# Dense experts of a transformer layer: the gate as one number per query, applied behind the second product

## Chip, cores and metric

One core of one Trainium2 chip runs the whole program in one launch. The metric is the device time of that launch in microseconds (us), the median of several runs. Engines are named as the profile names them: PE (TensorE), PEld (its weight loads), DVE (VectorE), ACT (ScalarE), POOL (GpSimd), SP (the queue that issues most DMAs).

## The reference, cut to what matters

The program is two decoder layers over 16 sequences of 128 tokens and 256 channels. Of its parts only the second one concerns us: a set of eight dense experts behind the first attention, followed by a layer norm.

```
h    = relu(einsum('edi,bsi->bsed', proj_in, x))       # 8 experts, 256 -> 512
o    = einsum('eid,bsed->bsei', proj_out, h)           # 512 -> 256
gate = einsum('bks,bkse->bse', weights, one_hot(ensembles, 8))
y    = einsum('bsei,bse->bsi', o, gate)
x2   = layernorm(x1 + y)
```

`weights` (`ctx_512`) and `ensembles` (`itok`, numbers 0 to 7) have the shape 16 x 128 keys x 128 queries. For a query and an expert the gate is the sum of the weights of the keys whose number is that expert. Every token goes through every expert; the gate is a factor, and it is never negative.

## The kernel before, in words

`program` runs eight stages one behind the other, with a barrier between them; the stage here is `experts0` (L799 to L1040), between `attention(CAUSAL)` and `attention(SCALED)`. `acc` holds all 2048 tokens by token (16 tiles of 128 x 256) and is loaded with x1; `xTh` and `xTl` hold their transpose, split into a high part rounded to fp32r and the low rest. Weights are split likewise by POOL (`split`, L852 to L860, a cast and a subtraction of 128 x 1024 for each of two matrices and each expert), into two sets of buffers, so that the next expert is split while this one is in use. Each product is three matmuls: high by high, low by high, high by low.

The loop runs over 8 experts and, in each, over 4 groups of 512 tokens: 32 steps, numbered m, written as a loop of 4 rounds with 8 steps each. One step is:

- PE, `first` (L880): four chunks of 128 hidden channels x 512 tokens, six matmuls each, into PSUM banks 4 and 5 in turn. A chunk may start when DVE has read the chunk two before it (L886).
- PE, `gates` (L874): a plain fp32 matmul of a 128 x 128 matrix of ones with `masked`, which sums over the keys (they lie on the partitions) and puts the sum on all partitions, in bank 6. ACT copies it to `gateB` (`keep_gates`, L931).
- PE, `second` (L894): 48 matmuls of 256 columns into banks 0 to 3, of the step before. So the order on PE is first(m), gates(m+1), second(m-1); at the end of a round second(7) follows second(6) directly.
- DVE, per step: `mask` (L952), which writes `masked` = weight where the number equals the expert's, 128 x 512; four `gated` (L959), `hidden` = max(z, 0) x gateB from PSUM into one of two buffers; ACT rounds each to `hidh` (L947); four `low` (L966), `hidl` = hidden - hidh, both inputs in SBUF; two `add` of 128 x 512 (L970) of the step two before. At the end of a round DVE waits for second(7) and adds steps 6 and 7 (L1030).

Everything is ordered by semaphores that count; the constants `..._C` are credits given at the start. Behind the loop DVE waits for all adds (L1033) and then does the layer norm, group by group: `statistics` (L980), a power on POOL (L870), `normalise` (L990). SP stores each group when it is normalised (L845 to L847), waits for the stores, and the next stage loads its first tile.

```
pe.wait_ge(e_tmp, m * HC + (c - 1 + TMP_C))                                   # L886: two banks
pe.matmul(bank[6][:], ones[:], masked[i % 2][:], start=True, stop=True)       # L878
dve.scalar_tensor_tensor(hidden[c % 2][:], bank[4 + c % 2][:], 0.0, gateB[i % 2][:], ALU.max, ALU.mult)
dve.tensor_tensor(hidl[i % 2][:, c, :], hidden[c % 2][:], hidh[i % 2][:, c, :].bitcast(F32), ALU.subtract)
```

Of the kernel before, what the change touches and what calls it, by code (L numbers as in the profile page):

```python
# [88 lines left out]
def program(nc, t, out):  # L89
    ctx = ExitStack()  # L90
    with ctx:
# [113 lines left out]
        e_gate_made = sem("e_gate_made")  # L205
# [3 lines left out]
        e_gate_kept = sem("e_gate_kept")  # L209
# [3 lines left out]
        e_number = sem("e_number")  # L213
        e_masked = sem("e_masked")
        e_tmp = sem("e_tmp")
# [6 lines left out]
        e_rstd = sem("e_rstd")  # L222

# [74 lines left out]
        with nc.Block() as block:  # L298
# [16 lines left out]
            def _(pool):  # L315
# [9 lines left out]
                for s_, credit in ((x_stored[0], 16), (x_stored[1], 16), (t_y, 14), (e_o_made, 2), (e_gate_made, 2), (e_gate_kept, 1),  # L325
                                   (e_tmp, 2), (e_lo, 2), (e_acc, 8), (e_wlo, 2),
                                   (f_xres, 1), (f_xT_made, KT), (f_res, GB), (f_done, GB), (f_stored, 16), (f_xT_kept, 1), (f_wB_kept, 1),
                                   (f_silu, 1), (f_lo, 1), (f_hid, 3), (f_o_made, 2), (f_logit_made, 1), (f_wB_made, 1), (f_exp, 1)):
                    pool.sem_inc(s_, credit)
# [466 lines left out]
        Y_C, O_C, GATE_C, KEPT_C, TMP_C, LO_C, ACC_C, WLO_C = 14, 2, 2, 1, 2, 2, 8, 2  # L796
        STEP = 2 * NGR

        def experts0(ctxs, itok, w_raw):  # L799
# [28 lines left out]
            with nc.Block() as block:  # L828
# [44 lines left out]
                def _(pe):  # L873
                    def gates(m, i):  # L874

                        pe.wait_ge(e_masked, m + 1)
                        pe.wait_ge(e_gate_kept, m + 1)
                        pe.matmul(bank[6][:], ones[:], masked[i % 2][:], start=True, stop=True).then_inc(e_gate_made, 1)  # L878

                    def first(m, e, i):  # L880
# [13 lines left out]
                    def second(m, e, i):  # L894
# [5 lines left out]
                        pe.wait_ge(e_acc, m * 2 + (ACC_C - 2))  # L900
# [17 lines left out]
                    gates(0, 0)  # L918
# [11 lines left out]
                def _(act):  # L930
                    def keep_gates(m, i):  # L931
                        act.wait_ge(e_gate_made, m + (1 + GATE_C))
                        act.wait_ge(e_tmp, m * HC + (TMP_C - HC))
                        act.copy(gateB[i % 2][:], bank[6][:]).then_inc(e_gate_kept, 1)

# [3 lines left out]
                    act.wait_ge(e_gate_made, 1 + GATE_C)  # L939
                    act.copy(gateB[0][:], bank[6][:]).then_inc(e_gate_kept, 1)  # L940
                    with act.Fori(0, E // 2) as j:
                        for i in range(STEP):
                            m = j * STEP + i
                            act.wait_ge(e_o_made, m + (O_C - 1))
                            for c in range(HC):
                                act.wait_ge(e_tmp, m * HC + (c + 1 + TMP_C))
                                act.copy(hidh[i % 2][:, c, :], hidden[c % 2][:]).then_inc(e_hi, 1)  # L947
                            keep_gates(m + 1, i + 1)

                @block.vector  # L950
                def _(dve):
                    def mask(m, i):  # L952

                        u, g = i // NGR % 2, i % NGR
                        dve.wait_ge(e_gate_made, m + (GATE_C - 1))
                        dve.scalar_tensor_tensor(masked[i % 2][:], itokf[:, cols(g)], number[u][:], ctxs[:, cols(g)],
                                                 ALU.is_equal, ALU.mult).then_inc(e_masked, 1)

                    def gated(m, i, c):  # L959

                        dve.wait_ge(e_z_made, m * HC + (c + 1))
                        dve.wait_ge(e_lo, m * HC + (c - 1 + LO_C))
                        dve.scalar_tensor_tensor(hidden[c % 2][:], bank[4 + c % 2][:], 0.0, gateB[i % 2][:],  # L963
                                                 ALU.max, ALU.mult).then_inc(e_tmp, 1)
# [5 lines left out]
                    def add(m, i, h):  # L970

                        if h == 0:
                            dve.wait_ge(e_o_made, m + (1 + O_C))
                            dve.wait_ge(e_acc, m * 2 + (ACC_C - 6))
                        b = i % NGR * GB + 2 * h
                        dve.tensor_tensor(flat(acc[:, b:b + 2, :]), flat(acc[:, b:b + 2, :]), bank[2 * (i % 2) + h][:], ALU.add).then_inc(e_acc, 1)
# [18 lines left out]

                    for u in range(2):
# [4 lines left out]
                    mask(0, 0)  # L1001
# [4 lines left out]
                    with dve.Fori(0, E // 2) as j:  # L1006
                        for i in range(STEP):
                            m = j * STEP + i
                            if (i + 1) % NGR == 0:
                                dve.wait_ge(e_number, j * 2 + ((i + 1) // NGR + 1))  # L1010
                            mask(m + 1, i + 1)
                            dve.wait_ge(e_gate_kept, m + (1 + KEPT_C))
                            dve.wait_ge(e_o_made, m + (O_C - 1))
                            gated(m, i, 0)
                            gated(m, i, 1)
                            low(m, i, 0)
                            if i >= 2:
                                add(j * STEP + (i - 2), i - 2, 0)
                            gated(m, i, 2)
                            low(m, i, 1)  # L1020
                            if i >= 2:
                                add(j * STEP + (i - 2), i - 2, 1)
                            gated(m, i, 3)
                            low(m, i, 2)
                            low(m, i, 3)
                            if i % NGR == 2:

                                dve.wait_ge(e_masked, m + 2)
                                dve.tensor_scalar(number[i // NGR][:], number[i // NGR][:], 2.0, None, ALU.add).then_inc(e_number, 1)
# [657 lines left out]
        with ExitStack() as scope:  # L1687
# [4 lines left out]
                                       (ctxs[:].rearrange("p (b n) -> p b n", b=NB), t["ctx"].rearrange("b p n -> p b n")),  # L1692
                                       (itok[:].rearrange("p (b n) -> p b n", b=NB), t["itok"].rearrange("b p n -> p b n"))])
# [19 lines left out]
def host_layout(inputs):  # L1713
# [32 lines left out]
    def shared_in(w):  # L1746
# [18 lines left out]
        "x": g["x"], "ctx": g["ctx_512"], "itok": g["itok_BxS2xS_0_7"],  # L1765
# [23 lines left out]
```

## Time and profile before

| | |
|---|---|
| median of 3 runs | 1821.77 us (1817.76, 1821.77, 1822.12) |
| span of the profiled execution | 1813.6 us |
| its own time | not marked; one of the three, 4.2 to 8.5 us above the span |
| mean granted clock of TensorE over the span | 0.932 |
| stage of the dense experts: first to last matmul of the loop | 237.69 to 646.46 us |
| TensorE, VectorE, ScalarE busy | 85%, 71%, 44% of the span |

A granted clock of 1.00 is 2.4 GHz and 0.50 is 1.2 GHz; a value between them is a mixture of both in that stretch. The records of matmuls overlap, since a matmul is entered before the one ahead of it has drained: what a matmul costs is read from the distance of the starts, not from its duration. Of VectorE, too, instructions that follow closely start a little before the record of the one before ends. "Idle before" and "waits" name the instruction whose end released the engine.

### The profile page before, as it was taken

Reading aid. Unit: us, or ns where it says so; the run is one execution under the profiler, and the core shown is the slowest. Engines: PE = TensorE matmul, PEld = TensorE weight load, DVE = VectorE, ACT = ScalarE, POOL = GpSimd, SP = SyncE. Lnnn points to the kernel's source line nnn. Section 1 sums busy time; section 2 is a strip of 40 time slices with the busy share of each in tenths; the row PEclk is TensorE's granted clock in tenths of the full one; section 3 lists DMA queues with packets and bytes.
Section 4 is the critical chain, followed back from the end, with each engine's and each line's share of the span. In section 5 each row is a group of like instructions: output and inputs, shape, how many; then the busy total and the mean of one; then the engine's idle time right before and its main releaser. Section 6 shows DMA issues by size and latency. Waiting matters only on the chain. (4 is left out here: it accounts for less than half of the span.)

```text
span 1813.6 us, 33083 instructions
## 1 busy us (share of the span) xinstructions
PE 1539.9 (85%) x9908; PEld 1151.8 (64%) x9909; DVE 1291.2 (71%) x2573; ACT 803.2 (44%) x2108; POOL 401.0 (22%) x474
## 2 busy tenths in 40 slices
PE   6999789999999949999636776699988999388997
PEld 4666578787887836666433444366656776277786
DVE  5888766566556558888525899599977999655554
ACT  4676532122212217777312222477756777133332
POOL 1212131111011022223232455212212222510000
PEclk9999999999999979999857889799998999689999
DMA  4200020000000045000143332000003100000000
GB/s 168 78 23 23 18 91 24 23 12 25 10 23 12 0 156 231 24 17 21 34 159 108 103 103 76 15 19 23 20 18 117 30 29 21 21 12 24 23 0 24
DMA packets 58953, 88.72 MB, mean 49 GB/s; under 512 B 9662, under 2 KB 45375, under 8 KB 58112
## 3 DMA queue, kind: packets, MB, share of 16 engines
q1 hardware_dynamic: 55008, 75.41, 12.8%
q0 software_dynamic: 3872, 12.41, 1.8%
q8 instruction: 37, 0.61, 0.1%
q14 instruction: 36, 0.29, 0.0%
HBM read 62.81 MB, written 25.90 MB: 49 GB/s over the span
## 5 line engine op out<-in xcount | busy, mean ns | idle before, releaser
L547 ACT ACTIVATE probs<-bank,negmax 128x128 f32<-128x128 f32 x1024 | 289.1, 386 | 80.9 <-DVE negmax L705 76.0
L947 ACT CAST hid_high<-hidden 128x512 fp32r<-128x512 f32 x128 | 79.4, 621 | 304.8 <-DVE hidden L963 304.8
L745 POOL TENSOR_TENSOR qlow<-qk,qhigh 128x512 fp32r<-128x512 f32 x64 | 85.1, 1330 | 541.2 <-ACT qhigh L591 541.2
L705 DVE TENSOR_REDUCE negmax<-bank 128x4 f32<-128x512 f32 x256 | 172.1, 686 | 19.5 <-PE bank L521 17.9
L701 DVE COPY probsT<-bank 128x512 f32<-128x512 f32 x256 | 169.7, 686 | 14.4 <-PE bank L421 12.3
L963 DVE SCALAR_TENSOR_TENSOR hidden<-bank,gateB 128x512 f32<-128x512 f32 x128 | 87.7, 688 | 125.1 <-PE bank L891 124.0
L905 PE MATMUL bank<-wb_high,hid_high 128*128 128x256 f32 x512 | 155.9, 305 | 0.0
L421 PE MATMUL bank<-ident,probs 128*128 128x128 f32 x1024 | 150.3, 280 | 0.0
L907 PE MATMUL bank<-wb_high,hid_low 128*128 128x256 f32 x512 | 145.0, 283 | 0.0
L906 PE MATMUL bank<-wb_low,hid_high 128*128 128x256 f32 x512 | 144.8, 283 | 0.0
L520 PE MATMUL bank<-kdiag,qhT 128*128 128x512 f32 x256 | 132.5, 518 | 2.6 <-ACT probs L547 2.2
L421 PEld LDWEIGHTS bank<-ident,probs 128*128 128x128 f32 x1024 | 111.5, 141 | 25.4 <-issue 20.8
L889 PE MATMUL bank<-xT_high,wa_high 128*128 128x512 f32 x256 | 105.8, 413 | 12.5 <-DVE hidden L963 11.2
L968 DVE TENSOR_TENSOR hid_low<-hidden,hid_high 128x512 fp32r<-128x512 f32 x128 | 103.2, 808 | 2.9
L890 PE MATMUL bank<-xT_low,wa_high 128*128 128x512 f32 x256 | 102.7, 401 | 0.0
L905 PEld LDWEIGHTS bank<-wb_high,hid_high 128*128 128x128 f32 x512 | 98.2, 192 | 6.7 <-issue 6.7
L891 PE MATMUL bank<-xT_high,wa_low 128*128 128x512 f32 x256 | 102.4, 400 | 0.0
L906 PEld LDWEIGHTS bank<-wb_low,hid_high 128*128 128x128 f32 x512 | 98.1, 192 | 6.7 <-issue 6.7
L536 PE MATMUL bank<-probsT,v 128*32 128x128 f32 x2048 | 99.4, 283 | 3.3 <-DVE probsT L701 1.2
L521 PE MATMUL bank<-kdiag,qlT 128*128 128x512 f32 x256 | 101.7, 397 | 0.0
L536 PEld LDWEIGHTS bank<-probsT,v 128*32 128x32 f32 x2048 | 43.1, 108 | 90.0 <-issue 63.9
L475 PE MATMUL bank<-wqkv,xT 128*128 128x512 f32 x192 | 97.5, 633 | 2.8 <-ACT xT L571 2.8
(265 smaller groups left out, 3620.9 us busy)
## 6 DMA issues: line engine op xcount, KB each, us to landing
x_dram<-xo SPq DMA_DIRECT2D x48, 128.0 KB, 1.7
x<-x_dram SPq DMA_DIRECT2D x48, 128.0 KB, 2.0
routed_dram<-fill POOLq DMA_DIRECT2D x1, 5934.0 KB, 25.8
t_row<-routed_dram SPq DMA_DIRECT2D x23, 258.0 KB, 2.7
t_b<-in_b SPq DMA_DIRECT2D x23, 256.0 KB, 3.1
w_raw<-in_wa SPq DMA_DIRECT2D x8, 512.0 KB, 3.2
w_raw<-in_wb SPq DMA_DIRECT2D x8, 512.0 KB, 3.2
wa<-in_wa SPq DMA_DIRECT2D x1, 4096.0 KB, 18.2
```

The lines of the kernel that those rows point to most:

```text
L421: ins = pe.transpose(dst[:, k * P:(k + 1) * P], src_of(k), ident[:])
L520: pe.matmul(s[:], qhT[:, g, :], kdiag[:, g], start=stage != CAUSAL, stop=False)
L536: ins = pe.matmul(OTB[HP * r:HP * (r + 1), g * P:(g + 1) * P], v[c.p][:, HG * g + r, :], probsT[g % 2][:, r, :], start=True, stop=True, sk ...
L547: ins = act.activation(probs[g][:, r, :], SB[g % 2][:, r * P:(r + 1) * P], ACT.Exp, bias=negmax[:, g, r:r + 1])
L701: dve.tensor_copy(probsT[g % 2][:].rearrange("p r q -> p (r q)"), PTB[g % 2][:]).then_inc(probsT_kept, 1)
L705: dve.tensor_reduce(negmax[:, g, :], SB[g % 2][:].rearrange("p (r k) -> p r k", r=HG), AX.X, ALU.max, negate=True).then_inc(max_kept, 1)
L889: pe.matmul(z[:], wah[u][:, k, w], xTh[:, k, cols(g)], start=k == 0, stop=False)
L890: pe.matmul(z[:], wah[u][:, k, w], xTl[:, k, cols(g)], start=False, stop=False)
L905: pe.matmul(o, hidh[i % 2][:, c, w], wbh[u][:, c, :], start=c == 0, stop=False)
L906: pe.matmul(o, hidh[i % 2][:, c, w], wbl[u][:, c, :], start=False, stop=False)
L907: ins = pe.matmul(o, hidl[i % 2][:, c, w], wbh[u][:, c, :], start=False, stop=c == HC - 1)
L968: dve.tensor_tensor(hidl[i % 2][:, c, :], hidden[c % 2][:], hidh[i % 2][:, c, :].bitcast(F32), ALU.subtract).then_inc(e_lo, 1)
```

## The change

The two inputs are given transposed, so that in SBUF the queries lie on the partitions and the keys along the free axis. The matmul with ones, its bank, ACT's copy of it, `gateB` and `hidden` go. DVE sums `masked` over the keys (`weigh`) into `gate`, one number per query. The hidden values are no longer multiplied by the gate: ACT rounds max(z, 0) straight from PSUM, DVE subtracts that from max(z, 0), read from PSUM too, and the gate multiplies the expert's output in `add`. PE has four banks, 4 to 7, for the chunks. The last two of the eight experts are written out as the last round, and the layer norm of a group stands behind the last add of that group.

```diff
-            masked = [sb(f"masked_{i}", [P, GB * P]) for i in range(2)]
-            gateB = [sb(f"gateB_{i}", [P, GB * P]) for i in range(2)]
-            hidden = [sb(f"hidden_{i}", [P, GB * P]) for i in range(2)]
+            masked = sb("masked", [P, GB * P])
+            gate = sb("gate", [P, STEP, GB])
...
@@ tensor
-                    def gates(m, i):
-
-                        pe.wait_ge(e_masked, m + 1)
-                        pe.wait_ge(e_gate_kept, m + 1)
-                        pe.matmul(bank[6][:], ones[:], masked[i % 2][:], start=True, stop=True).then_inc(e_gate_made, 1)
-
                     def first(m, e, i):
...
-                            z = bank[4 + c % 2]
-                            pe.wait_ge(e_tmp, m * HC + (c - 1 + TMP_C))
+                            z = bank[4 + c]
+                            pe.wait_ge(e_lo, m * HC + (c - 3 + LO_C))
...
-                            gates(m + 1, i + 1)
@@ scalar
-                                act.wait_ge(e_tmp, m * HC + (c + 1 + TMP_C))
-                                act.copy(hidh[i % 2][:, c, :], hidden[c % 2][:]).then_inc(e_hi, 1)
-                            keep_gates(m + 1, i + 1)
+                                act.wait_ge(e_z_made, m * HC + (c + 1))
+                                act.activation(hidh[i % 2][:, c, :], bank[4 + c][:], ACT.Relu).then_inc(e_hi, 1)
@@ vector
+                    def mask(m, e, i):
+
+                        u, g = i // NGR, i % NGR
+                        if g == 0:
+                            dve.wait_ge(e_number, e + 2)
+                        dve.wait_ge(e_gate, m + 1)
+                        dve.scalar_tensor_tensor(masked[:], itokf[:, cols(g)], number[u][:], ctxs[:, cols(g)],
                                                  ALU.is_equal, ALU.mult).then_inc(e_masked, 1)
+                    def weigh(m, i):
+                        dve.wait_ge(e_masked, m + 1)
+                        dve.tensor_reduce(gate[:, i, :], masked[:].rearrange("p (b k) -> p b k", b=GB), AX.X, ALU.add).then_inc(e_gate, 1)
+
+                    def add(m, i, half):
+
+                        if half == 0:
+                            dve.wait_ge(e_gate, m + 2)
+                            dve.wait_ge(e_o_made, m + (1 + O_C))
+                            dve.wait_ge(e_acc, m * GB + (ACC_C - 3 * GB))
+                        for b in range(2 * half, 2 * half + 2):
+                            to = acc[:, i % NGR * GB + b, :]
+                            dve.scalar_tensor_tensor(to, bank[2 * (i % 2) + half][:, (b % 2) * D:(b % 2 + 1) * D], gate[:, i, b:b + 1], to,
+                                                     ALU.mult, ALU.add).then_inc(e_acc, 1)
 
                     def low(m, i, c):
                         dve.wait_ge(e_hi, m * HC + (c + 1))
-                        dve.tensor_tensor(hidl[i % 2][:, c, :], hidden[c % 2][:], hidh[i % 2][:, c, :].bitcast(F32), ALU.subtract).then_inc(e_lo, 1)
+                        dve.scalar_tensor_tensor(hidl[i % 2][:, c, :], bank[4 + c][:], 0.0, hidh[i % 2][:, c, :].bitcast(F32),
+                                                 ALU.max, ALU.subtract).then_inc(e_lo, 1)
...
+                    def step(j, i):
+                        m, e = j * STEP + i, j * 2 + i // NGR
+                        mask(m, e, i)
+                        dve.wait_ge(e_o_made, m + (O_C - 1))
+                        low(m, i, 0)
+                        weigh(m, i)
+                        low(m, i, 1)
+                        if i >= 2:
+                            add(m - 2, i - 2, 0)
+                        low(m, i, 2)
+                        if i >= 2:
+                            add(m - 2, i - 2, 1)
+                        low(m, i, 3)
...
-                    with dve.Fori(0, E // 2) as j:
+                    with dve.Fori(0, E // 2 - 1) as j:
                         for i in range(STEP):
+                            step(j, i)
                         for i in (STEP - 2, STEP - 1):
                             for h in range(2):
                                 add(j * STEP + i, i, h)
-                    dve.wait_ge(e_acc, E * NGR * 2 + ACC_C)
-                    for g in range(NGR):
-                        statistics(g)
-                        if g:
-                            normalise(g - 1)
-                    normalise(NGR - 1)
+                    for i in range(STEP):
+                        step(E // 2 - 1, i)
+                        if i - 2 >= NGR:
+                            dve.wait_ge(e_acc, (E * NGR - STEP + i - 1) * GB + ACC_C)
+                            statistics(i - 2 - NGR)
+                            normalise(i - 2 - NGR)
+                    for i in (STEP - 2, STEP - 1):
+                        for h in range(2):
+                            add((E // 2 - 1) * STEP + i, i, h)
+                        dve.wait_ge(e_acc, (E * NGR - STEP + i + 1) * GB + ACC_C)
+                        statistics(i - NGR)
+                        normalise(i - NGR)
```

The input `ctx` stays beside the new `ctx_by_query` and `itok_by_query`, since a later stage reads it. The loads of both in `attention(CAUSAL)` keep their shapes and sizes.

## Rows read from the trace of the kernel before

**Rows 1.** The page: span, and the busy time of TensorE (PE) and VectorE (DVE).
```profile
span 1813.6 us, 33083 instructions
PE 1539.9 (85%) x9908; PEld 1151.8 (64%) x9909; DVE 1291.2 (71%) x2573; ACT 803.2 (44%) x2108; POOL 401.0 (22%) x474
```

**Rows 2.** Waits of TensorE, 237 to 652 us: us, times, longest.
```profile
PE bank L889 <- DVE hidden L963: 11.2, 6, 3.2
```

**Rows 3.** Timeline of TensorE over one step: start us, us, engine, line.
```profile
270.48 0.40 PE L889 MATMUL bank<-xT_high,wa_high 128*128 128x512 f32 x1
...
276.09 1.02 PE L878 MATMUL bank<-masked,ones 128*128 128x512 f32 x2
276.55 0.68 PE L905 MATMUL bank<-wb_high,hid_high 128*128 128x256 f32 x1
...
282.58 0.28 PE L907 MATMUL bank<-wb_high,hid_low 128*128 128x256 f32 x1
282.70 0.40 PE L889 MATMUL bank<-xT_high,wa_high 128*128 128x512 f32 x1
```

**Rows 4.** Timeline of TensorE: first matmul of the loop over the experts.
```profile
237.69 0.50 PE L889 MATMUL bank<-xT_high,wa_high 128*128 128x512 f32 x1 [1.32 <-DVE xT_low L1004]
```

**Rows 5.** Windows: us, then busy us of PE, PEld, DVE, ACT, POOL; granted clock, DMA.
```profile
260.00:330.00 70.00, 70.00 (x425) 60.76 (x424) 44.08 (x67) 17.82 (x30) 7.20 (x4) 1.00 0.05 16
340.00:360.00 20.00, 16.79 (x80) 13.26 (x79) 14.89 (x18) 5.91 (x10) 5.56 (x3) 0.91 0.16 52
```

**Rows 6.** Groups of VectorE by line: out<-in, count, busy us, mean ns, idle before.
```profile
L968 DVE TENSOR_TENSOR hid_low<-hidden,hid_high 128x512 fp32r<-128x512 f32 x128 | 103.2, 808 | 2.9
L963 DVE SCALAR_TENSOR_TENSOR hidden<-bank,gateB 128x512 f32<-128x512 f32 x128 | 87.7, 688 | 125.1 <-PE bank L891 124.0
L705 DVE TENSOR_REDUCE negmax<-bank 128x4 f32<-128x512 f32 x256 | 172.1, 686 | 19.5 <-PE bank L521 17.9 <-issue 0.5
L712 DVE TENSOR_TENSOR y<-bank,xb 128x256 f32<-128x256 f32 x64 | 26.7, 417 | 10.2 <-PE bank L507 10.0
```

**Rows 7.** Group of ScalarE by line: a split of 128x512 from PSUM.
```profile
L938 ACT CAST xT_high<-bank 128x512 fp32r<-128x512 f32 x8 | 4.4, 592 | 13.4 <-PE bank L916 13.4
```

**Rows 8.** Timelines: a mask of an earlier step; three engines behind the loop head at 542.98.
```profile
255.07 0.74 DVE L956 SCALAR_TENSOR_TENSOR masked<-itok,number,ctxs 128x512 f32<-128x512 f32 x1
...
542.98 0.40 PE L889 MATMUL bank<-xT_high,wa_high 128*128 128x512 f32 x1
...
543.28 1.28 DVE L976 TENSOR_TENSOR acc<-acc,bank 128x512 f32<-128x512 f32 x2 [4.47 <-PE bank L907]
544.48 2.90 DVE L956 SCALAR_TENSOR_TENSOR masked<-itok,number,ctxs 128x512 f32<-128x512 f32 x1
...
544.46 2.37 POOL L860 TENSOR_TENSOR wa_low<-w_raw,wa_high 128x1024 fp32r<-128x1024 f32 x1
...
548.03 0.73 PE L889 MATMUL bank<-xT_high,wa_high 128*128 128x512 f32 x1 [2.08 <-DVE hidden L963]
```

**Rows 9.** Timeline of the end of the stage and the next stage's first matmul.
```profile
646.18 0.28 PE L907 MATMUL bank<-wb_high,hid_low 128*128 128x256 f32 x1
646.59 1.28 DVE L976 TENSOR_TENSOR acc<-acc,bank 128x512 f32<-128x512 f32 x2 [4.47 <-PE bank L907]
647.91 1.41 DVE L982 BATCH_NORM_STATS2 stg<-acc 128x6 f32<-128x256 f32 x4
...
649.76 0.17 DVE L988 TENSOR_SCALAR varg<-mvg 128x4 f32<-128x4 f32 x1
...
658.19 2.83 DVE L993 TENSOR_SCALAR acc<-acc,mvg,rstdg 128x256 f32<-128x256 f32 x8
658.36 1.24 POOL L870 TENSOR_TENSOR rstdg<-varg,minus_half 128x4 f32<-128x4 f32 x1 [1.97 <-DVE varg L988]
...
666.68 0.69 PE L421 MATMUL bank<-ident,x 128*128 128x128 f32 x2 [20.22 <-DMA x<-x_dram]
```

**Rows 10.** Group of ScalarE by line: a load of its function table.
```profile
L1571 ACT ACT_TABLE_LOAD x4 | 5.1, 1283 | 12.4 <-PE bank L1501 12.3
```

More of the change, by code:

```diff
@@ L222, in program @@
         e_rstd = sem("e_rstd")
+        e_masked = sem("e_masked")
+        e_gate = sem("e_gate")
+        e_number = sem("e_number")
         r_loaded = [sem(f"r_loaded_{g}") for g in range(NGR)]
@@ L323, in _ @@
                 pool.wait_ge(init, 6)
-                for s_, credit in ((x_stored[0], 16), (x_stored[1], 16), (t_y, 14), (e_o_made, 2), (e_gate_made, 2), (e_gate_kept, 1),
-                                   (e_tmp, 2), (e_lo, 2), (e_acc, 8), (e_wlo, 2),
+                for s_, credit in ((x_stored[0], 16), (x_stored[1], 16), (t_y, 14), (e_o_made, 2),
+                                   (e_lo, 4), (e_acc, 16), (e_gate, 1), (e_wlo, 2),
                                    (f_xres, 1), (f_xT_made, KT), (f_res, GB), (f_done, GB), (f_stored, 16), (f_xT_kept, 1), (f_wB_kept, 1),
@@ L795, in program @@
         R_ONEHOT, R_DIFF = 12, 13
-        Y_C, O_C, GATE_C, KEPT_C, TMP_C, LO_C, ACC_C, WLO_C = 14, 2, 2, 1, 2, 2, 8, 2
+        Y_C, O_C, LO_C, ACC_C, WLO_C = 14, 2, 4, 16, 2
         STEP = 2 * NGR
@@ L899, in second @@
                         pe.wait_ge(e_lo, m * HC + (HC + LO_C))
-                        pe.wait_ge(e_acc, m * 2 + (ACC_C - 2))
+                        pe.wait_ge(e_acc, m * GB + (ACC_C - GB))
                         for b in range(GB):
@@ L930, in _ @@
                 def _(act):
[L931 to L934, printed above, removed]
                     for n in range(KT * NGR):
@@ L938, in _ @@
                         act.copy(xTh[:, n % KT, cols(n // KT)], bank[n % 4][:]).then_inc(e_xTh, 1)
-                    act.wait_ge(e_gate_made, 1 + GATE_C)
-                    act.copy(gateB[0][:], bank[6][:]).then_inc(e_gate_kept, 1)
                     with act.Fori(0, E // 2) as j:
@@ L959, in gated @@
[L959 to L964, printed above, removed]
+                    def mask(m, e, i):
[4 more added lines that the diff above has]
+                        dve.scalar_tensor_tensor(masked[:], itokf[:, cols(g)], number[u][:], ctxs[:, cols(g)],
+                                                 ALU.is_equal, ALU.mult).then_inc(e_masked, 1)
@@ L966, in low @@
                     def low(m, i, c):
                         dve.wait_ge(e_hi, m * HC + (c + 1))
-                        dve.tensor_tensor(hidl[i % 2][:, c, :], hidden[c % 2][:], hidh[i % 2][:, c, :].bitcast(F32), ALU.subtract).then_inc(e_lo, 1)
[L970 to L976, printed above, removed]
+                        dve.scalar_tensor_tensor(hidl[i % 2][:, c, :], bank[4 + c][:], 0.0, hidh[i % 2][:, c, :].bitcast(F32),
+                                                 ALU.max, ALU.subtract).then_inc(e_lo, 1)
@@ L994, in normalise @@
                                               ALU.subtract, ALU.mult).then_inc(e_done, 1)
+                    def step(j, i):
[11 more added lines that the diff above has]
+                        low(m, i, 3)
+                        if i % NGR == NGR - 1:
+                            dve.tensor_scalar(number[i // NGR][:], number[i // NGR][:], 2.0, None, ALU.add).then_inc(e_number, 1)
                     for u in range(2):
@@ L1000, in _ @@
                     dve.wait_ge(e_number, 2)
-                    mask(0, 0)
                     for n in range(KT * NGR):
@@ L1005, in _ @@
                                           ALU.subtract).then_inc(e_xTl, 1)
-                    with dve.Fori(0, E // 2) as j:
+                    with dve.Fori(0, E // 2 - 1) as j:
                         for i in range(STEP):
[L1008 to L1029, printed above, removed]
+                            step(j, i)
                         for i in (STEP - 2, STEP - 1):
```

16 lines of the change are left out of this document (3 added, 13 removed).

## The prediction

> **What bounds the kernel now.** The page [rows 1] says only that PE is the busiest engine; the share is a mean over eight stages, so the change has to be read in its own stage, from 237.69 us [rows 4] to 646.46 us, the end of the last matmul [rows 9]: 408.8 us for 32 steps. The timeline of PE over one step [rows 3] comes next. `first` starts at 270.48, the matmul with ones at 276.09, `second` at 276.55, the next `first` at 282.70. A step is 12.22 us without a pause, so PE is the bound here. 32 such steps are 391.0 us; 17.7 us are left over. The list of waits gives 11.2 us of them, all of PE for `hidden` [rows 2]. The windows add a part: behind a loop head the granted clock is 0.91 over 20 us, in a stretch that runs through it is 1.00 [rows 5]. There are three such heads inside the stage, all with 0.91; PE had paused there, up to 3.2 us [rows 2], and the clock was at its lower level for a while behind it. Of 20 us at 0.91 1.8 us are lost, three times 5.4 us. The last 1.1 us are loop heads and the first step.
>
> Behind the stage the timeline [rows 9] shows a tail in which PE does nothing: adds from 646.59, then four groups of statistics and normalising, the last ending at 661.02, store and load, the next matmul at 666.68.
>
> **The matmul with ones** goes from every step. Its price is read from starts, not from its record: 276.55 - 276.09 = 0.46 us up to `second`, and `second` takes 6.15 us where its 48 matmuls, 0.12 us apart (282.58 to 282.70), make 5.76: another 0.39. Together 0.85 us, 32 times: **27.2 us**, all on the path. The loop's steps become 11.37 us, 363.8 us in all. The 33rd one, ahead of the loop, hides behind the split of xT; so does the first mask. ACT loses its copies, which nobody waited for.
>
> **The waits for `hidden` and the clock behind them.** The cause is in the timeline behind a loop head [rows 8]: DVE first adds two halves (543.28, 1.28 us), then `mask` takes 2.90 us instead of the 0.74 of an earlier one, because POOL's subtraction runs from 544.46; only then comes the `gated` that frees one of two banks, and PE has waited 2.08 us by 548.03. `low` suffers in the same way: mean 808 ns, where `gated`, which has one input in PSUM, has a mean of 688 [rows 6]. After the change PE has four banks, so at a loop head the whole next `first` needs nothing of DVE; the one behind it needs bank 4 some 5.8 us after the head. DVE by then: 0.3 us of latency, four adds of 128x256 (see below, 1.5 us), `mask`, held by POOL to 4.4 us after the head as in these rows (547.38), then one `low`, 0.69: free at 5.0 to 5.1 us. 0.7 us of slack, and 1 us or more at the next three chunks, which need theirs every 1.4 us while DVE has at most 1.4 us of work between them. `low` now reads PSUM and one tile of SBUF, the kinds of inputs of `gated`, so I count no hold for it. I take **16.6 us** (11.2 + 5.4) as gone and keep the 1.1 us. Behind the change nothing of DVE is late; what ends PE's idling is PE itself.
>
> **What DVE has to do in a step.** mask 0.74, weigh 0.69 (`tensor_reduce` of 128x512: 686 ns), four `low` at 0.69 (price of `gated`), four adds of 128x256 at 0.42 (the nearest row is a sum of PSUM and SBUF of that size, 417 ns) [rows 6]: 5.9 us of 11.37. ACT rounds from PSUM in 0.59 [rows 7], four times 2.4 us. Both have room, so these costs are nothing on the path; without that cover (PE under 5.9 us a step) they would be all of it. The new waits: `weigh` and `low` wait in turn with work between them, `add` waits for a `second` two steps old, and behind each only DVE's own queue waits. The update of the expert number is one tiny operation an expert, as before. An add with a factor per partition from PSUM is in no row: below, 0.35 us (four small instructions in 1.41 us in the tail) [rows 9], above, 0.69 of a whole 512-wide operation; 0.42 is taken as the nearest shape. In the loop all three are covered; in the tail four of them cost 1.4 to 2.8 us; 1.5 is taken, as starts there lie closer than durations.
> By the Trainium skill ("Perfetto Trace Analysis", Optimizing Scalar/DVE Operations) an access of DVE costs some 60 ns on SBUF and 125 ns on PSUM, which speaks against moving `low`'s source and cutting the adds: by it, an estimate, 0.5 us more of DVE work a step, covered, and 0.13 to 0.25 us at the end of the tail.
>
> **ACT's function.** Relu is in no row. If it has its own table, a load costs 1.28 us [rows 10]: one at the first step, covered by the spare banks, and one ahead of the next stage's first tanh, on the path. Bounds 0 and 1.3 us; I take 0, as the rounding copies between Exp and tanh needed none. The Trainium skill ("ScalarE: Activation LUTs", Table sets) lists exp, tanh and relu in one set.
>
> **The layer norm in the last expert.** Groups 0 and 1 have 4.7 us each (statistics 2.0: 647.91 to 649.93; power 1.24 and latency; normalising 1.4) [rows 9]. DVE's 5.9 us and this are 10.6, under 11.37: covered. Group 2 comes when second(30) ends, 5.76 us before the last matmul: latency 0.13, adds 1.5, statistics 2.0, power 1.4, normalising 1.4 are 6.4, so 0.7 us past the end. Then group 3: adds 1.5, statistics 2.0, power 1.4, normalising 1.4: it ends 7.0 us after the last matmul. Before it was 661.02 - 646.46 = 14.6. Store, barrier and load behind it are as before, since the last store waits for the last group in both. **7.5 us.** Bounds: 5.7 (adds at 0.69, twice, a part past the end) and 8. The loads of the transposed inputs are of the same size, in a stage whose end does not wait for them: 0.
>
> **Sum.** 27.2 + 16.6 + 7.5 = 51.3 us. Span 1813.6 - 51.3 = 1762.3. The profiled execution's own time is one of the three shown, 4.2 to 8.5 us above its span; I subtract from their median, 1821.8 - 51.3 = **1770.5 us**, a ratio of 0.972. A repeat of this kernel can't be told from no change within about 0.3%.
>
> **Rivals.**
> 1. *The wait at the loop heads stays.* The slack of 0.7 us goes if adds take 0.69 us each and the hold of `mask` comes later, or if `weigh` or `low` is held too. Then PE pauses again and the clock falls again. For it: mask's hold of 2.90 us is unchanged and everything behind it queues. Against it: in the same place PE had only two banks. Whole price 16.6 us: 1787. By the Trainium skill ("SBUF — State Buffer", Who interferes with whom) a VectorE instruction with two SBUF inputs blocks against a GpSimd one that reads SBUF, one with at most one doesn't, and a reduction never does, so only `mask` would be held, as in my sum. Chance 0.08.
> 2. *The norm is not hidden:* DVE falls behind in the last round, or group 2 and 3 run one after the other behind the end, so that little of the tail goes. Against it: 0.8 us to spare in each step. 1771 + 7 = 1778. Chance 0.06.
> 3. *Slower: the clock.* PE would run 365 us without any pause, the loop before had pauses. If the chip granted half speed for a share f of that, the stage takes 365 / (1 - f/2); at f = 0.25 it is 417 us and the gain is gone, at 0.3 it is 429 and the time 1835. Against it: the steps of [rows 3] ran with PE full and at full rate (0.12 us for 256 columns), and the lower clock is seen behind pauses only [rows 5]. Chance 0.02.
> 4. *No effect:* the matmul with ones was shadow work and its time comes back between the others. Against it: the steps are full, each start follows from the last. Chance 0.01: 1821.
>
> **Numbers.** My forecast has 0.83. Its own range is 1766 to 1775 (adds, a table load, the 4 us by which runs of the kernel before differ). The range reaches up to most of rivals 1 and 2 in part: 1764 to 1783. Faster by over 0.3%: 0.97; within 0.3%: 0.01; slower: 0.02.
>
> **What would show it.** The steps of PE 11.37 us apart; no wait of PE for DVE in the loop and clock 1.00 throughout; the stage's matmuls done in 364 to 366 us; `mask` still up to 2.9 us, `low` at 0.69 with no long ones; about 7 us from last matmul to last normalising and about 13 from it to the next stage's first. Waits of PE on `low` would prove rival 1; a step longer than 11.4 would prove my price of the ones wrong; a third of the gain outside this stage would mean that I looked at the wrong place.

## The result, and the profile after

The changed kernel has a median of 1764.25 us (5 runs, 1748.83 to 1767.96), the kernel before one of 1817.76 us (5 runs, 1810.58 to 1822.12, with the three shown above among them). The ratio is 0.9696, with a 95% interval of 0.9654 to 0.9737. The prediction had 1770.5 us and 0.972, with a range of its own from 1766 to 1775 us, so the measured median lies 1.8 us below that range. The profiled execution of the changed kernel took 1748.83 us, with a span of 1747.0 us: the lowest of its five.

First the timeline of PE over one step of the changed kernel (start us, us, engine, line), which answers to [rows 3].

```profile
267.05 0.40 PE L880 MATMUL bank<-xT_high,wa_high 128*128 128x512 f32 x1
...
272.65 0.28 PE L896 MATMUL bank<-wb_high,hid_high 128*128 128x256 f32 x1
...
278.35 0.40 PE L880 MATMUL bank<-xT_high,wa_high 128*128 128x512 f32 x1
```

`first` runs from 267.05 to 272.65, `second` to 278.35: 5.60 + 5.70 = 11.30 us in place of 12.22. Next the waits of PE from 237 to 605 us, and the windows row of the whole loop (busy us of PE, PEld, DVE, ACT, POOL, then granted clock), which answer to [rows 2] and [rows 5].

```profile
PE bank L880 <- DVE xT_low L1004: 1.9, 1, 1.9
```

```profile
240.00:600.00 360.00, 360.00 (x2292) 324.73 (x2292) 190.28 (x358) 76.06 (x128) 53.02 (x31) 1.00 0.07 23
```

No wait for DVE is left in the loop, PE is busy for all of 360 us, at clock 1.00. The groups of DVE and ACT (count, busy us, mean ns, idle before) answer to [rows 6] and [rows 7].

```profile
L959 DVE SCALAR_TENSOR_TENSOR hid_low<-bank,hid_high 128x512 fp32r<-128x512 f32 x128 | 87.7, 689 | 141.7 <-ACT hid_high L929 139.1
L954 DVE SCALAR_TENSOR_TENSOR acc<-bank,gate,acc 128x256 f32<-128x256 f32 x128 | 54.9, 476 | 25.1 <-PE bank L898 25.1
L939 DVE SCALAR_TENSOR_TENSOR masked<-itok,number,ctxs 128x512 f32<-128x512 f32 x32 | 34.5, 1078 | 0.4
L944 DVE TENSOR_REDUCE gate<-masked 128x4 f32<-128x512 f32 x32 | 21.6, 675 | 0.0
L929 ACT ACTIVATE hid_high<-bank 128x512 fp32r<-128x512 f32 x128 | 76.5, 598 | 277.5 <-PE bank L882 277.5
```

`low` (L959) takes 689 ns, never held. The new adds (L954) take 476 ns. `mask` (L939) is still held at times, with a mean of 1078 ns; the reduction `weigh` (L944) is not, 675 ns. The timeline behind the loop head at 510.16 us answers to [rows 8].

```profile
510.16 0.39 PE L880 MATMUL bank<-xT_high,wa_high 128*128 128x512 f32 x1
...
510.36 1.66 DVE L954 SCALAR_TENSOR_TENSOR acc<-bank,gate,acc 128x256 f32<-128x256 f32 x4 [4.04 <-PE bank L898]
511.93 2.66 DVE L939 SCALAR_TENSOR_TENSOR masked<-itok,number,ctxs 128x512 f32<-128x512 f32 x1
514.51 0.68 DVE L959 SCALAR_TENSOR_TENSOR hid_low<-bank,hid_high 128x512 fp32r<-128x512 f32 x1
...
511.64 2.41 POOL L857 TENSOR_TENSOR wa_low<-w_raw,wa_high 128x1024 fp32r<-128x1024 f32 x1
```

The same queue as before: four adds, then `mask`, 2.66 us beside POOL's subtraction, then `low` at 514.51. It ends 5.0 us after the head, as forecast, and now PE does not wait for it. The end of the stage answers to [rows 9].

```profile
600.49 0.28 PE L898 MATMUL bank<-wb_high,hid_low 128*128 128x256 f32 x1
612.92 0.69 PE L419 MATMUL bank<-ident,x 128*128 128x128 f32 x2 [12.15 <-DMA x<-x_dram]
...
595.17 1.66 DVE L954 SCALAR_TENSOR_TENSOR acc<-bank,gate,acc 128x256 f32<-128x256 f32 x4
...
600.01 1.38 DVE L977 TENSOR_SCALAR acc<-acc,mvg,rstdg 128x256 f32<-128x256 f32 x4 [1.12 <-POOL rstdg L867]
601.31 1.65 DVE L954 SCALAR_TENSOR_TENSOR acc<-bank,gate,acc 128x256 f32<-128x256 f32 x4
602.99 1.41 DVE L966 BATCH_NORM_STATS2 stg<-acc 128x6 f32<-128x256 f32 x4
...
606.14 1.38 DVE L977 TENSOR_SCALAR acc<-acc,mvg,rstdg 128x256 f32<-128x256 f32 x4 [1.12 <-POOL rstdg L867]
```

The last matmul ends at 600.77 (600.49 + 0.28, taken as 646.46 was). Group 2 is normalised by 601.39, 0.6 us behind it, group 3 by 607.52, 6.8 us behind it. The next stage's first matmul follows at 612.92, 12.2 us behind, in place of 20.2.

From the stage's first loop matmul (237.21) to the next stage's first (612.92) it is 375.7 us; before it was 666.68 - 237.69 = 429.0. That is 53.3 us. Yet the two profiled spans are 66.6 us apart. The other 13 us lie elsewhere: 16.0 us in the head of the last stage, where nothing was changed, and 3.7 us in the slots and the attention behind them, less 6.4 us that the routing stage took longer (the table below has all three). In the last stage DVE casts the first tokens for the second set of experts while POOL splits weights. The kernel before (DVE's cast, then PE's first product):

```profile
1569.55 14.51 DVE L1593 CAST f_xTh<-f_xgT 128x512 fp32r<-128x512 f32 x1 [9.67 <-ACT f_xgT L1571]
...
1588.30 0.79 PE L1507 MATMUL bank<-f_xTh,f_w7gh 128*128 128x512 f32 x1 [14.77 <-DVE f_xTl L1595]
```

and the changed one:

```profile
1518.93 0.73 DVE L1578 CAST f_xTh<-f_xgT 128x512 fp32r<-128x512 f32 x1 [9.71 <-ACT f_xgT L1556]
...
1522.77 0.77 PE L1492 MATMUL bank<-f_xTh,f_w7gh 128*128 128x512 f32 x1
```

One and the same cast took 14.51 us and 0.73 us. Whether that belongs to the change had to be tried.

### The profile page after: what moved, and what is told of

It is laid out like the page before. It is cut to its first block and busy times, and to the rows that moved or that the text cites. A ratio compares the mean times of both kernels' runs of the same rounds, so it can differ in the third digit from the quotient of the medians.

```text
span 1747.0 us, 32560 instructions
## 1 busy us (share of the span) xinstructions
PE 1506.0 (86%) x9820; PEld 1138.4 (65%) x9843; DVE 1211.4 (69%) x2540; ACT 784.3 (45%) x2075; POOL 400.1 (23%) x474
## 5 line engine op out<-in xcount | busy, mean ns | idle before, releaser
L929 ACT ACTIVATE hid_high<-bank 128x512 fp32r<-128x512 f32 x128 | 76.5, 598 | 277.5 <-PE bank L882 277.5
L959 DVE SCALAR_TENSOR_TENSOR hid_low<-bank,hid_high 128x512 fp32r<-128x512 f32 x128 | 87.7, 689 | 141.7 <-ACT hid_high L929 139.1
L896 PE MATMUL bank<-wb_high,hid_high 128*128 128x256 f32 x512 | 144.3, 282 | 0.0
L880 PE MATMUL bank<-xT_high,wa_high 128*128 128x512 f32 x256 | 101.9, 398 | 1.9 <-DVE xT_low L1004 1.9
L473 PE MATMUL bank<-wqkv,xT 128*128 128x512 f32 x192 | 97.8, 634 | 2.8 <-ACT xT L569 2.8
L898 PEld LDWEIGHTS bank<-wb_high,hid_low 128*128 128x128 f32 x512 | 96.4, 188 | 0.0
```

The lines of the kernel that those rows point to most:

```text
L880: pe.matmul(z[:], wah[u][:, k, w], xTh[:, k, cols(g)], start=k == 0, stop=False)
L896: pe.matmul(o, hidh[i % 2][:, c, w], wbh[u][:, c, :], start=c == 0, stop=False)
L898: ins = pe.matmul(o, hidl[i % 2][:, c, w], wbh[u][:, c, :], start=False, stop=c == HC - 1)
```

## The experiments

Ten runs followed, three of them of the two kernels unchanged. The table has, for each profile, the durations of four stretches, each the difference between two first starts on the timeline: the dense stage (load of `acc` to the next stage's first fill by POOL), routing (first load of rows to the first scattered row), the slots and the attention behind them (first scattered row to the start of the fourth attention), and the head of the last stage (POOL's first cast to the first normalised tile). The last column is the median of all executions of that run; the runs were made in four sets, in which the kernel before had medians of 1817.76, 1816.84, 1814.05 and 1816.88 us. "POOL yields" is an edit in the last stage, described below.

| kernel | dense stage | routing | slots and attention | head of last stage | median us |
|---|---|---|---|---|---|
| before, first profile | 439.7 | 29.4 | 429.7 | 97.7 | 1817.76 |
| before, second profile | 440.0 | 35.4 | 433.8 | 98.0 | |
| before, POOL yields | 440.4 | 29.3 | 430.5 | 80.2 | 1803.05 |
| before, three banks | 433.7 | 32.5 | 430.1 | 97.7 | 1810.8 |
| changed, first profile | 386.0 | 35.8 | 426.0 | 81.7 | 1764.25 |
| changed, second profile | 384.8 | 35.4 | 429.5 | 98.5 | 1762.33 |
| changed, third profile | 384.1 | 35.6 | 430.5 | 97.9 | |
| changed, POOL yields | 384.1 | 35.8 | 426.7 | 80.2 | 1746.08 |
| changed, ones back | 414.8 | 29.1 | 430.7 | 97.8 | 1791.42 |
| changed, two banks | 406.3 | 35.4 | 426.5 | 81.7 | 1780.7 |
| changed, norm behind | 394.1 | 29.1 | 425.9 | 97.7 | 1776.05 |
| changed, three banks | 404.1 | 29.2 | 429.4 | 98.5 | 1782.84 |

**The changed kernel again.** No edit.

> The changed kernel once more, as the base of this set. The first profile of it ended 66.6 us ahead of the one of before, but only 53.8 us of that lie ahead of the next stage's first matmul; 15.9 us come from the last stage, where the cast of f_xTh took 14.51 us before and 0.73 us after beside a train of POOL instructions, and some 3 us go the other way. Theory (luck): which way that cast goes differs between executions of one and the same kernel. Then the dense stage repeats, 375.7 us (+-0.5) from its first loop matmul to the next stage's first matmul, while the span differs by up to 16 us between executions, and the median stands near 1764, some 53 us under before. Rival (a gain further on): the shorter stage shifts the later ones so that the cast never is held; then every execution is near 1749 and none near 1765.

Measured: 1762.33 us (1761.53 to 1768.21), ratio 0.9700 (0.9675 to 0.9725). Its dense stage repeats within 1.2 us (384.8), while the head of the last stage took 98.5 us, with the cast held for 14.87 us. From the first loop matmul to the next stage's first it is 374.4 us, which is 0.8 below the 375.2 to 376.2 expected: the first profile had a granted clock of 0.72 from 237 to 243 us, at the start of the loop, and this one 1.00. The rival falls: the changed kernel meets the hold as well. The median stands where the theory had it.

**The matmul with ones put back.**

```diff
                             pe.wait_ge(e_lo, m * HC + (c - 3 + LO_C))
+                            if c == 0:
+                                pe.matmul(z[:], ones[:], ctxs[:, 0:GB * P], start=True, stop=True)
```

> The changed kernel with the matmul of ones put back in front of each first, on a fixed tile, its result overwritten. Theory (it lay on the path, 0.85 us a step): the stage's loop is longer by 32 x 0.85 = 27 us, 390 to 392 us for the loop, steps 12.15 to 12.22 us apart. It also tells whether the 48 matmuls of second take 5.70 us (as in the changed kernel) or 5.76 us (as before) beside it. Rival (it was shadow work): the loop grows by under 5 us.

The matmul stands in front of `first` here, not behind it, and waits for nothing of DVE, so the run prices the matmul alone. The timeline of PE over one step:

```profile
293.35 1.02 PE L879 MATMUL bank<-ctxs,ones 128*128 128x512 f32 x2
293.81 0.79 PE L882 MATMUL bank<-xT_high,wa_high 128*128 128x512 f32 x1
...
299.80 0.28 PE L898 MATMUL bank<-wb_high,hid_high 128*128 128x256 f32 x1
...
305.56 1.02 PE L879 MATMUL bank<-ctxs,ones 128*128 128x512 f32 x2
```

A step is 305.56 - 293.35 = 12.21 us: 0.46 before `first`, 5.99 for `first` in place of 5.60, and 5.76 for `second` in place of 5.70. The matmul costs 0.91 us a step, 29.1 us in 32 steps. The dense stage became 30.0 us longer than in the changed kernel of the same set, the median 29.1 us. It lay on the path, and its price was more than what could be read at its own edges.

**Two banks in place of four.**

```diff
-                            z = bank[4 + c]
-                            pe.wait_ge(e_lo, m * HC + (c - 3 + LO_C))
+                            z = bank[4 + c % 2]
+                            pe.wait_ge(e_lo, m * HC + (c - 1 + LO_C))
```

(ACT and DVE read the same two banks.)

> The changed kernel with two banks for the chunks in place of four. Theory (the four banks take away the waits at the loop heads and the low clock behind them): pauses come back. At a head the first low comes 5.0 us after it and the third chunk wants its bank 2.8 us after it, so 2 us a head at least, three heads, with the clock at 0.91 behind them: 6 to 17 us more. Rival (the waits came from low being held by POOL's port, and reading from PSUM alone cures it): under 3 us more and clock 1.00.

The waits of PE in the loop, and the timeline of PE over one `first`:

```profile
PE bank L880 <- DVE hid_low L959: 8.1, 5, 2.2
```

```profile
268.63 0.39 PE L880 MATMUL bank<-xT_high,wa_high 128*128 128x512 f32 x1
...
274.50 0.28 PE L896 MATMUL bank<-wb_high,hid_high 128*128 128x256 f32 x1
```

The dense stage took 406.3 us, 21.5 more than with four banks; the expectation reached to 17. Two things make up most of it. At the heads the pauses are back, 8.1 us. The clock fell to 0.91 over 20 us (335 to 355 us) behind the first of them only, a loss of 1.8 us; behind the other two heads, where PE paused as long, it stayed at 1.00. And in every step `first` takes 5.87 us in place of 5.60 (268.63 to 274.50), 32 x 0.27 = 8.7 us. That part was in nobody's sum. Together that is 18.6 us; the start of the loop had a lower clock too, as in the first profile of the changed kernel, against which the stage is 20.3 us longer. Before the change a bank was free when `gated` had read it once; now ACT reads it and then DVE, 0.60 + 0.69 us one behind the other, and with the starts of both that does not quite fit into the 1.4 us of the chunk between: the matmuls across the boundary are 0.41 us apart in place of 0.23.

**The layer norm behind the loop.** The statistics and normalising of all groups stand behind the last add, in the order of the kernel before.

```diff
                         step(E // 2 - 1, i)
-                        if i - 2 >= NGR:
-                            dve.wait_ge(e_acc, (E * NGR - STEP + i - 1) * GB + ACC_C)
-                            statistics(i - 2 - NGR)
-                            normalise(i - 2 - NGR)
```

> The changed kernel with the statistics and normalising of all four groups behind the last add, as before the change. Theory: the tail from the last matmul of the stage to the next stage's first matmul goes from 12.3 us back to 20.2 us or 0.3 more, since four small adds stand where two large ones stood; 7.5 to 8.3 us more in all. Rival (the store or the barrier sets the end): under 3 us more.

The last matmul of the loop and the first of the next stage:

```profile
599.38 0.28 PE L898 MATMUL bank<-wb_high,hid_low 128*128 128x256 f32 x1
620.13 0.69 PE L419 MATMUL bank<-ident,x 128*128 128x128 f32 x2 [20.47 <-DMA x<-x_dram]
```

From the end of the one (599.38 + 0.28) to the other it is 20.5 us, against 12.2. That is 8.3 us, the upper end of what was expected; the dense stage took 394.1 us, 9.3 more than in the second profile of the changed kernel and 8.1 more than in the first. The store and the barrier do not hide it. The medians are 13.7 us apart (1776.05 and 1762.33); the profiled execution, 1764.20 us, is 10.7 us below the next of its four others, so where the 4 to 5 us beyond the stage lie is not shown.

**POOL yields in the last stage, with the changed kernel.** The weights' split waits, before the third of ten units, until DVE has split the first tokens.

```diff
                     for k in range(UNITS):
+                        if k == 2:
+                            pool.wait_ge(f_split, 2 * KT)
```

> The changed kernel with one edit in the last stage: POOL waits, before it splits the third of ten units of weights, until VectorE has split the first tokens (f_split). In the six profiles so far the stretch from the last stage's first POOL cast to its first normalised tile is 81.7 us (two of them, cast of f_xTh 0.7 us) or 97.7 us (four, cast held 14.5 us). Theory (the hold costs 16 us in those executions and is chance): the stretch is 82 to 86 us in this profile, no cast over 3 us, the median is 6 to 16 us under the changed kernel's 1762 to 1764, and the spread between executions shrinks. Rival (the hold is hidden elsewhere): no change of the median beyond 0.3%.

The first cast of DVE and POOL's next instruction on the timeline, and the eight casts of that line (min, median, max ns, first and last start):

```profile
1518.79 0.43 DVE L1580 CAST f_xTh<-f_xgT 128x512 fp32r<-128x512 f32 x1 [9.72 <-ACT f_xgT L1558]
...
1521.08 0.40 POOL L1466 CAST f_w7gh<-w7g 128x256 fp32r<-128x256 f32 x1 [3.53 <-DVE f_xTl L1582]
```

```profile
L1580 DVE CAST f_xTh<-f_xgT x8: 420/424/428, 1518.8 to 1683.3; 128x512 fp32r<-128x512 f32 x8
```

POOL waited 3.53 us, no cast took more than 428 ns, the head of the last stage went to 80.2 us, which is below the 82 to 86 expected and 1.5 below the profiles without a hold. The median is 1746.08 us (6 runs, 1743.97 to 1747.09), a ratio of 0.9623 (0.9588 to 0.9659) to the kernel before: this version beats both. The spread between executions went from 19 us in the first run of the changed kernel and 7 us in the second to 3 us. The rival falls.

**The same edit in the kernel before.**

> The kernel before with the same edit in the last stage alone. Theory: it gains what the changed kernel gains from it, 6 to 16 us, so that the difference between the two kernels with this edit is the dense stage's 54 us less what the routing stage gives back. It also tells whether the routing stage takes 29 us with the kernel before (from its first load to the first scattered row), as in its one profile, or 35 us, as in both profiles of the changed kernel. Rival: no gain, the cast's hold belongs to the profiled executions only.

1803.05 us (12 runs), ratio 0.9938 (0.9916 to 0.9959), 11 us under the 1814.05 us of the runs of before beside it, with 80.2 us for the head of the last stage. The interval leaves out 1, so the rival (a hold in profiled executions only) falls. With this edit in both, the kernels are 57.0 us apart, and the dense stages of their profiles 56.3 us; the expectation had 54 for the stage. Routing took 29.3 us.

**A third profile of the changed kernel, a second of the kernel before.**

> The changed kernel, a third profile: dense stage 385 to 386 us, routing from the first load to the first scattered row 35.5 us if that time goes with the kernel, 29 us in some executions if it is chance; last stage 81.7 or 97.7 us.

> The kernel before, a second profile: dense stage 439 to 440 us; routing 29.4 us if that time goes with the kernel, 35.5 in some executions if it is chance; last stage 81.7 or 97.7 us.

1768.53 us and 1826.94 us. The dense stages repeat, 384.1 us (0.9 below the 385 to 386 expected) and 440.0 us. The cast was held in both (head of the last stage 97.9 and 98.0). Routing took 35.6 us in the changed kernel, and 35.4 us in the kernel before, which had 29.4 in its first profile. So that difference is not tied to the change. What it is, the windows rows of that stretch show (before in its first profile, changed, before in its second; clock behind the busy times):

```profile
900.00:932.00 32.00, 15.29 (x100) 14.90 (x100) 9.66 (x38) 4.61 (x9) 0.73 (x4) 0.61 0.42 136
```

```profile
846.40:885.00 38.60, 21.56 (x100) 21.17 (x100) 9.66 (x38) 4.90 (x9) 0.88 (x4) 0.50 0.35 112
```

```profile
903.80:939.20 35.40, 21.55 (x100) 21.16 (x100) 9.66 (x38) 4.90 (x9) 0.30 (x2) 0.50 0.37 119
```

The same 100 matmuls keep PE busy for 15.3 us at a mean clock of 0.61 and for 21.6 us at 0.50.

**Three banks in the kernel before.** Chunks use banks 4, 5, 7 and 5.

```diff
-                            z = bank[4 + c % 2]
-                            pe.wait_ge(e_tmp, m * HC + (c - 1 + TMP_C))
+                            z = bank[(4, 5, 7, 5)[c]]
+                            pe.wait_ge(e_tmp, m * HC + (c - (3 if c % 2 == 0 else 1) + TMP_C))
```

> The kernel before with three banks for the chunks (4, 5, 7 and 5 again), so that at a loop head three chunks need nothing of VectorE and only the fourth waits; nothing else is changed, POOL still holds mask and low. Theory (the number of banks alone removes the waits at the loop heads): PE's waits for hidden fall from 11.2 us to under 5 and most of the low clock behind them goes, the dense stage takes 426 to 434 us in place of 440. Rival (the hold by POOL makes DVE late by more than a bank can cover): 438 us or more.

The waits of PE in the loop:

```profile
PE bank L889 <- DVE hidden L963: 9.2, 5, 2.7
```

The dense stage took 433.7 us, at the upper end of the range; the waits fell only from 11.2 to 9.2 us, not below 5. The windows behind the heads:

```profile
340.00:360.00 20.00, 17.34 (x95) 14.16 (x94) 14.34 (x17) 5.10 (x10) 4.13 (x3) 1.00 0.16 52
440.00:460.00 20.00, 17.33 (x87) 13.69 (x87) 14.34 (x17) 5.46 (x10) 4.80 (x3) 0.91 0.16 52
```

The clock stayed at 1.00 behind the first and the third head and fell to 0.91 behind the second, though PE had paused 2.7 us at the first as well. So most of the gain is the clock's: the loop is 5.4 us shorter, of which 2.0 are waits. A bank more moves the pause from the third chunk to the fourth, and there PE still meets a DVE that `mask` and `low`, held by POOL, have made late. The rival (438 us or more) has the mechanism of the waits right and the stage's time wrong. The median, 1810.8 us, has a ratio of 0.9974 (0.9935 to 1.0013), which is not told from no change. More banks alone were not the cure; what else of the change was needed, the `low` that is no longer held or the shorter work of DVE in a step, no run separates.

**Three banks in the changed kernel.**

```diff
-                            z = bank[4 + c]
-                            pe.wait_ge(e_lo, m * HC + (c - 3 + LO_C))
+                            z = bank[(4, 5, 7, 5)[c]]
+                            pe.wait_ge(e_lo, m * HC + (c - (3 if c % 2 == 0 else 1) + LO_C))
```

> The changed kernel with three banks. With two banks first took 5.88 us in place of 5.60 in every step, as a bank is now held for ACT's and DVE's reading one behind the other, and PE waited 8.1 us at the loop heads; the dense stage went from 384 to 386 up to 406.3 us. Theory (both parts come from the chunk that returns to its bank two chunks later): with three banks two of four chunks still do, so half of the 0.27 us a step stays, some 4 us, and at the heads the fourth chunk waits under 1 us each: the dense stage takes 388 to 394 us. Rival (the heads alone matter, the first chunk above all): 386 us or less.

```profile
PE bank L880 <- DVE hid_low L959: 7.4, 5, 2.0
```

404.1 us, far above the 388 to 394 expected; two banks had 406.3. The theory of halves falls: `first` took 5.87 us here as with two banks. Only one chunk of a step, the fourth, still returns to its bank two chunks later, and its boundary is 0.41 us wide as the third's was with two banks; with two banks the third chunk's wait delays the fourth by as much, so that one wait a step is all in either case. At the heads 7.4 us of waits stayed. The rival (386 us or less) falls too. Of the four banks it is the fourth that pays.

## Why the prediction was right or wrong, point by point

**Steps that held.** PE bounds the stage; the step became shorter by what left PE; the new work of DVE and ACT cost nothing on the path. `mask` is held as before (2.66 us) and the first `low` behind a loop head ends at 5.0 us, the figure of the prediction, with room to the next `first`. The waits for `hidden` and the low clock behind them went entirely: the loop went from 408.8 to 363.6 us (237.21 to 600.77), 45.2 us, of which the ones are 29.1 by their own experiment; the 16.1 left answer to the 16.6 forecast. In the three later profiles, which had no lower clock at the start, the loop took 362.0 to 362.1 us, and 17.6 us are left. How much clock a pause costs varies, as the runs with two and three banks show. The longest pauses of the kernel before lay in the second `first` of a round, not in the one that the prediction read, and POOL had held `low` ahead of `mask` there:

```profile
346.69 2.83 DVE L956 SCALAR_TENSOR_TENSOR masked<-itok,number,ctxs 128x512 f32<-128x512 f32 x1
350.18 0.79 PE L889 MATMUL bank<-xT_high,wa_high 128*128 128x512 f32 x1 [3.21 <-DVE hidden L963]
```

The forecast came right there too. The tail gave 8.1 us where 7.5 stood, and the norm ended 6.8 us after the last matmul, forecast 7.0. An add took 476 ns in place of 417, which the rest of the tail made up for. Relu brought no table load into this stage: no such row stands at L929. None of the rivals came: the waits went, the norm was hidden, the clock stayed at 1.00 over 360 us of unbroken work, and the ones were on the path.

**The term that was mis-sized: the ones.** "Together 0.85 us" was read at the two edges where the matmul touches its neighbours. It is 0.91 us. The missing 0.06 is in `second`, which takes 5.76 us with the ones put back into the changed kernel and 5.70 us in most steps without them (in the kernel before its matmuls are 0.120 us apart, in the changed one 0.119); the prediction had taken the 5.76 of before as what `second` costs by itself. Over 32 steps that is 29.1 in place of 27.2 us. Why 48 matmuls run 1% faster then was not tried.

**The step that failed: the base and the range.** The measured median missed the forecast by 6.3 us and its own range, 1766 to 1775, by 1.8 us; it lies just inside the wide range, which begins at 1764. The sum of the change was 2.2 us short: the medians are 53.5 us apart, forecast 51.3. The other 4.0 us are the base. The sum was subtracted from the median of three executions, 1821.8 us; with two more that median is 1817.8, and in the three later sets, of 9, 17 and 13 executions, it was 1814.05 to 1816.88. Three executions were too few, and the one term for their scatter, "the 4 us by which runs of the kernel before differ", was taken from the same three: the executions of the kernel before in the later sets lie between 1798.6 and 1822.6 us, but for one at 1826.6. From the median of five the same sum gives 1766.5 us, and the range would begin at 1762. That the base was high by that much was chance, and no term of the range stood for a stage outside the change that differs between executions. The runs show three such stages: routing (29.4 and 35.4 us in two profiles of the kernel before), the slots and the attention behind them (429.7 and 433.8), and a cast of DVE in the last stage that is held for 12 to 15 us in most profiles and not in others. The last is worth 16 us of a profile, and it was to be seen in the profile of before, as a wait of 14.8 us of PE; the prediction looked no further than its own stage. With it, executions of the changed kernel lay between 1749 and 1769 us, across the low end of the range. Since most profiles of both kernels had the hold, it does not explain the 4.0 us; which stage gave them is open.

**The forecast of what would show a miss** has one sentence that could mislead: "a third of the gain outside this stage would mean that I looked at the wrong place". A fifth of the 66.6 us between the two profiled spans lay outside, and the largest part of it, the cast, was a difference between two executions, not the change.

**What stays open.** In the changed kernel with its dense stage as it is, routing took 35.4 to 35.8 us in four profiles of four; in the kernel before 29, 29, 32 (with three banks) and 35, and in the four variants of the changed kernel with another stage length 29 three times and 35 once. Its matmuls run at either clock, and which one may hang on when the stage begins, which is not shown. Four profiles cannot settle whether the change gives 6 us back there; the 57.0 us between the medians with POOL yielding, beside 56.3 us of the dense stage, speak against more than a small part.

**Two rules that the prediction weighed.** By the Trainium skill, "Perfetto Trace Analysis", section Optimizing Scalar/DVE Operations, an access to PSUM costs DVE some 125 ns against 60 on SBUF. `low` from PSUM took a median of 692 ns, where the one from SBUF took 684, so 8 ns and not 65, and here the trace decides. By the Trainium skill, "SBUF — State Buffer", section Who interferes with whom, a VectorE instruction with two SBUF inputs contends with a GpSimd one that reads SBUF, one with at most one does not, and a reduction never does. `mask` at up to 2.73 us, `low` at no more than 693 ns and `weigh` at 675 ns agree.

## What to carry to other kernels

Price a matmul that leaves a full engine by the distance from one step to the next with and without it, not by its own edges: a neighbour may run a per cent faster once it is gone. When two engines read a PSUM bank one behind the other in place of one, give the bank back to the matmuls more chunks later; here the fourth bank was worth some 19 us (404.1 to 384.8). And before trusting a difference between two profiled spans, lay the stages side by side: one operation of VectorE beside a train of GpSimd instructions can make 16 us of chance, and one wait of GpSimd for it gained 14 us by the ratios (0.9700 to 0.9623) in the changed kernel and 11 us in the kernel before.

## What the runs showed of the hardware that was not expected

VectorE's cast of f_xTh reads and writes SBUF, 128x512, and takes 0.42 us alone. Beside POOL's split of weights, which is a train of casts and subtractions of 0.4 and 0.7 us with no gap, it was held for 14.51 us in one execution, while 26 POOL instructions began and ended; in another execution, beside the same instructions, it took 0.73 us. Behind a single long POOL instruction the delay was much shorter: the `mask` at 511.93 us, begun during a subtraction of 2.41 us, ended 0.54 us behind it. Of the ten profiles without the yield eight had the hold (11.8 to 14.9 us), of both kernels. With the train broken by one wait no cast took more than 428 ns. What decides between the two is open: the held casts began 0.16 to 0.34 us behind the start of a POOL subtraction, the two others 0.22 and 0.28 us.
